# A graph kernel's merged stage: another order of its operations on ACT, DVE and PE

## What was changed

The diff changes the order of calls in the three `tail` functions and the semaphore plans that follow from it. In ACT's program logarithm and exponential of the same tile now follow each other (`rows_rstd`, the dense norm of layer 2 and the last norm), the preload of the table moves from the end of `dense_new` behind `rows_square`, and the last norm is cut in two functions, with the next rows' logarithm and exponential between them. Layer 2's steps take other places on all three engines.

```diff
@@ -424,16 +424,17 @@
         do_sem = par_sems("s_dn_out", DW)
 
         def paired(*names):
-            return [(name, g) for pair in (PAIR_A, PAIR_B) for name in names for g in pair]
-
-        R_act = Steps(sem("s_dn_ract"), paired("square", "ln", "rstd"))
+            groups = [(n,) if isinstance(n, str) else n for n in names]
+            return [(name, g) for pair in (PAIR_A, PAIR_B) for group in groups for g in pair for name in group]
+
+        R_act = Steps(sem("s_dn_ract"), paired("square", ("ln", "rstd")))
         R_dve = Steps(sem("s_dn_rdve"), paired("sum", "mean", "centered", "sumsq", "norm"))
         ds = flat(d1s)[:, 0:DW * 32].rearrange("p (g k r) -> p g k r", g=DW, k=4)
         pkr = [a.rearrange("p (r c) -> p r c", r=8) for a in pk_tiles]
         zr = [a.rearrange("p (r c) -> p r c", r=8) for a in z]
         D_pe = Steps(sem("s_dn_pe"), paired("z", "h", "c3", "v3", "gr", "gz", "gh", "gi", "c4", "v4", "out"))
-        D_act = Steps(sem("s_dn_act"), paired("z", "relu", "sq3", "ln3", "r3", "r", "zg", "n",
-                                              "sq4", "ln4", "r4", "out"))
+        D_act = Steps(sem("s_dn_act"), paired("z", "relu", "sq3", ("ln3", "r3"), "r", "zg", "n",
+                                              "sq4", ("ln4", "r4"), "out"))
         D_dve = Steps(sem("s_dn_dve"), paired("y3", "x3", "q", "a", "nx", "unx", "y4", "x4"))
 
         def turn_before(i, g):
@@ -1530,29 +1531,28 @@
                     tt(L2.dve.done("y3"), w2[g][9][:, :], w2[g][5][:, :], w2[g][8][:, :], ALU.add)
 
             def tail(i, more=True):
-                l2_flags(i)
                 dense_y3(i, PAIR_A)
                 dense_x3(i, PAIR_A)
+                l2_flags(i)
                 rows_mean(i, PAIR_B)
                 dense_new(i, PAIR_A)
                 dense_y4(i, PAIR_A)
                 rows_var(i, PAIR_B)
+                rows_norm(i, PAIR_B)
                 dense_x4(i, PAIR_A)
-                rows_norm(i, PAIR_B)
+                dense_y3(i, PAIR_B)
+                dense_x3(i, PAIR_B)
                 l2_msg(i)
-                dense_y3(i, PAIR_B)
-                l2_agg(i)
-                dense_x3(i, PAIR_B)
                 if more:
                     rows_mean(i + 1, PAIR_A)
+                l2_agg(i)
                 dense_new(i, PAIR_B)
                 dense_y4(i, PAIR_B)
-                l2_y3(i)
                 if more:
                     rows_var(i + 1, PAIR_A)
+                    rows_norm(i + 1, PAIR_A)
                 dense_x4(i, PAIR_B)
-                if more:
-                    rows_norm(i + 1, PAIR_A)
+                l2_y3(i)
             for k in G:
                 dve.wait_ge(L1.sca[k], ALL)
             rows_mean(0, PAIR_A)
@@ -1929,19 +1929,19 @@
             def tail(i):
                 dense_rows_in(i, PAIR_A)
                 dense_layer2(i, PAIR_A)
+                dense_gates(i, PAIR_A)
                 l2_rows_in(i)
-                dense_gates(i, PAIR_A)
+                dense_norm(i, PAIR_A)
                 l2_centre(i)
-                l2_var(i)
-                dense_norm(i, PAIR_A)
                 dense_rows_out(i, PAIR_A)
                 dense_rows_in(i, PAIR_B)
+                l2_var(i)
                 dense_layer2(i, PAIR_B)
                 dense_gates(i, PAIR_B)
+                dense_norm(i, PAIR_B)
                 l2_h(i)
-                dense_norm(i, PAIR_B)
+                dense_rows_out(i, PAIR_B)
                 l2_rows_out(i)
-                dense_rows_out(i, PAIR_B)
             for k in G:
                 pe.wait_ge(L1.sca[k], ALL)
             over_rounds(pe, tail, DROUNDS - 1)
@@ -2268,7 +2268,6 @@
                 for g in pair:
                     after_act(R_dve, i, "sumsq", g)
                     run(R_act.done("ln"), ds[:, g, 2, :], ds[:, g, 1, :], ACT.Ln, scale=1.0 / C, bias=eps_col[:, :])
-                for g in pair:
                     after_act(R_act, i, "ln", g)
                     after_act(R_dve, i - 1, "norm", g)
                     run(R_act.done("rstd"), ds[:, g, 3, :], ds[:, g, 2, :], ACT.Exp, scale=-0.5)
@@ -2302,16 +2300,16 @@
                 for g in pair:
                     after_act(D_dve, i, "a", g)
                     run(D_act.done("n"), wd[g][5][:, :], wd[g][4][:, :], ACT.Tanh, bias=dg_b[:, 2:3])
-                act.preload_act_table_set(LN_EXP)
 
             def dense_norm(i, pair):
                 for g in pair:
                     after_act(D_pe, i, "c4", g)
                     run(D_act.done("sq4"), wd[g][0][:, :], dps[g][0][:, :], ACT.Square)
+
+            def dense_rstd(i, pair):
                 for g in pair:
                     after_act(D_pe, i, "v4", g)
                     run(D_act.done("ln4"), wd[g][1][:, :], dps[g][1][:, :], ACT.Ln, bias=eps_col[:, :])
-                for g in pair:
                     after_act(D_act, i, "ln4", g)
                     after_act(D_dve, i, "x3", g)
                     run(D_act.done("r4"), wd[g][2][:, :], wd[g][1][:, :], ACT.Exp, scale=-0.5)
@@ -2368,28 +2366,32 @@
                     run(L2.act.done("out"), ot3[:, g, :, :], ps[g][1][:, :].rearrange("p (t k) -> p t k", t=4), ACT.Copy)
 
             def tail(i, more=True):
-                l2_pack(i)
                 dense_layer2(i, PAIR_A)
                 dense_gates(i, PAIR_A)
-                l2_rows_in(i)
+                l2_pack(i)
                 dense_new(i, PAIR_A)
                 rows_square(i, PAIR_B)
+                act.preload_act_table_set(LN_EXP)
+                l2_rows_in(i)
+                dense_norm(i, PAIR_A)
+                rows_rstd(i, PAIR_B)
+                dense_rstd(i, PAIR_A)
                 l2_square(i)
-                dense_norm(i, PAIR_A)
-                l2_rstd(i)
-                rows_rstd(i, PAIR_B)
                 dense_rows_out(i, PAIR_A)
                 dense_layer2(i, PAIR_B)
+                l2_rstd(i)
                 dense_gates(i, PAIR_B)
                 dense_new(i, PAIR_B)
                 if more:
                     rows_square(i + 1, PAIR_A)
-                l2_relu(i)
+                act.preload_act_table_set(LN_EXP)
                 dense_norm(i, PAIR_B)
                 if more:
                     rows_rstd(i + 1, PAIR_A)
+                dense_rstd(i, PAIR_B)
+                l2_relu(i)
+                dense_rows_out(i, PAIR_B)
                 l2_rows_out(i)
-                dense_rows_out(i, PAIR_B)
             for k in G:
                 act.wait_ge(L1.sca[k], ALL)
             rows_square(0, PAIR_A)
```

## What the kernel has to compute

```python
def _layernorm(x, axis=-1, eps=1e-05):
    m = jnp.mean(x, axis=axis, keepdims=True)
    v = jnp.var(x, axis=axis, keepdims=True)
    return (x - m) / jnp.sqrt(v + eps)
...
        agg = _gcn_agg(features, src, dst, n_nodes)      # layer 2
        conv_h = features - agg
        h = conv_h @ W.T + b
        return jax.nn.relu(h)
...
        r = jax.nn.sigmoid(ir + hr)                      # end of layer 3
        z = jax.nn.sigmoid(iz + hz)
        n = jnp.tanh(i_n + r * h_n)
        return (1.0 - z) * n + z * x
...
    x = _layernorm(x + _L2_gnn_ref(x, L2_gnn_W, L2_gnn_b, src, dst), axis=-1)
    x = _layernorm(x + _L3_gnn_ref(...), axis=-1)
```

## Where the time went without the edit

| what | value |
|---|---|
| median of 3 runs | 4942.6 us |
| the profiled execution | 4944.16 us, span 4942.3 us |
| busy over the whole span | PE 2667.5 us (54%), DVE 2582.6 us (52%), ACT 2276.2 us (46%), POOL 2727.3 us (55%) |
| merged stage: first to last of the 50 table loads of `dense_new` | 2457.2 to 4081.7 us, two a round |
| busy in 660 us of that stage (2700 to 3360) | PE 523.38 us, DVE 394.69 us, ACT 472.01 us, POOL 158.98 us |
| TensorE clock granted in these 660 us | 0.93 of full speed |

### Its profile

How to read it: one execution, slowest core, us unless ns; L and a number is a source line. 1 busy time by engine, 2 the same in 40 slices (tenths; PEclk the granted TensorE clock), 3 DMA queues, 4 the chain that set the end, 5 groups by cost and what they waited for, 6 DMA issues and landing times.

```text
span 4942.3 us, 44883 instructions
## 1 busy us (share of the span) xinstructions
PE 2667.5 (54%) x7624; PEld 1212.1 (25%) x7624; DVE 2582.6 (52%) x3979; ACT 2276.2 (46%) x4060; POOL 2727.3 (55%) x2605
## 2 busy tenths in 40 slices
PE   0344435544222222200287787778777775877776
PEld 0222222211111111100133333333333332323232
DVE  7677773333355555520165665556656652655554
ACT  0255542222222222210267777777777773655554
POOL 7468826777677777747612222222222206777775
PEclk9766665555555555555699999999999996988887
DMA  4245532222112121212222222222222213433331
GB/s 67 86 148 175 172 137 80 63 63 63 36 35 47 35 47 35 46 37 50 51 62 61 56 60 64 59 54 62 62 59 56 62 42 88 122 90 103 100 96 55
DMA packets 339937, 356.70 MB, mean 72 GB/s; under 512 B 202628, under 2 KB 226121, under 8 KB 339719
## 3 DMA queue, kind: packets, MB, share of 16 engines
q1 hardware_dynamic: 238450, 276.36, 18.6%
q0 software_dynamic: 82560, 78.77, 7.8%
q10 hardware_dynamic: 18836, 0.60, 0.3%
HBM read 255.40 MB, written 107.30 MB: 73 GB/s over the span
## 4 chain that ended last, share of the span: by engine, by line
PE 29%; POOL 26%; issue 17%; DVE 12%; ACT 8%; DMA 6%; ACTq 1%; SPq 0%; DVEq 0%; POOLq 0%
PE ps L1702 23%; POOL gat L886 8%; POOL T L891 4%; POOL out L891 3%; POOL d1x L882 3%; POOL d1x L886 3%; POOL eca L882 3%; ACT ksign L2074 3%; PE ps L1720 2%; POOL dli L886 2%; DMA T<-d1o 2%; DVE ksign L1047 2%; PE ps L1952 2%; DVE sc L1059 1%; DVE d1s L1103 1%
## 5 line engine op out<-in xcount | busy, mean ns | idle before, releaser
L882 POOL DMA_INDIRECT gat<-T,idx x392 | 389.4, 993 | 1178.8 <-PE ps L1902 1057.7
L882 POOL DMA_INDIRECT sc<-in_x,idxo x392 | 460.3, 1174 | 181.3 <-issue 113.1
L1702 PE MATMUL ps<-ksign,mats 128*128 128x512 f32 (+1 forms) x636 | 415.4, 752 | 142.0 <-DVE ksign L1056 98.9
L1726 PE MATMUL ps<-mats,ksign 64*128 64x64 f32 (+1 forms) x540 | 85.9, 305 | 736.5 <-DVE ksign L1047 736.5
L1047 DVE TENSOR_TENSOR ksign<-ps,ksign 128x512 f32<-128x512 f32 (+1 forms) x208 | 141.6, 687 | 610.7 <-ACT ksign L2074 609.8
L1720 PE MATMUL ps<-mats,pk 128*128 128x128 f32 x536 | 118.9, 385 | 557.5 <-DVE pk L1047 285.2
L2074 ACT ACTIVATE ksign<-ps 128x512 f32<-128x512 f32 (+1 forms) x301 | 179.6, 597 | 512.3 <-PE ps L1702 277.8
L882 POOL DMA_INDIRECT d1x<-X,idx x196 | 206.1, 1052 | 182.8 <-DMA d1x<-H 123.4
L882 POOL DMA_INDIRECT eca<-M,idx x196 | 188.4, 961 | 146.4 <-DMA M<-dn 79.9
L1726 PEld LDWEIGHTS ps<-mats,ksign 64*128 64x128 f32 (+1 forms) x540 | 63.4, 185 | 821.7 <-issue 617.4
L891 POOL DMA_INDIRECT T<-ot,sst x204 | 198.3, 972 | 106.9 <-issue 58.8
(11 more groups left out here) (449 smaller groups left out, 7531.8 us busy)
## 6 DMA issues: line engine op xcount, KB each, us to landing
mk<-MK SPq DMA_DIRECT2D x152, 256.0 KB, 3.6
T<-d1o SPq DMA_DIRECT2D x32, 805.7 KB
dn<-T SPq DMA_DIRECT2D x100, 257.8 KB
d1x<-in_x SPq DMA_DIRECT2D x32, 781.2 KB
out<-sc SPq DMA_DIRECT2D x100, 250.0 KB
M<-dn SPq DMA_DIRECT2D x51, 266.0 KB, 10.9
sc<-EAT SPq DMA_DIRECT2D x25, 512.0 KB
d1r<-RW SPq DMA_DIRECT2D x25, 512.0 KB, 4.0
```

Source lines behind the costliest of these rows:

```text
L882: pool.indirect_dma_start(out=dest, out_offset=None, in_=table, in_offset=bass.IndirectOffsetOnAxis(ap=index, axis=0)).then_inc(done, 16)
L1702: m = pe.matmul(dest, lhsT, rhs, start=(k == 0), stop=(k == len(parts) - 1))
L1726: m = pe.transpose(dest[:, rows * t:rows * (t + 1)], a[0:rows, blk[t]], ident[0:rows, 0:rows])
```

## Timing with the edit

Change in run time: +1.9%.

The changed kernel takes 5035.73 us, the median of 4 runs (5033.86 to 5043.92), against 4943.18 us for the kernel before beside it: ratio 1.0191, 95% interval 1.0174 to 1.0209. That is 92.6 us more. The two profiled executions differ by 99.8 us (spans 5042.1 and 4942.3 us).

What follows compares the result with a forecast made beforehand. No engine was taken as full: the merged stage's 25 rounds were bound by the latency of half A plus half B. About -6 and +10 us gave +4 us a round, 95 us over 25: 5035 us, range 4970 to 5090.

Steps and rivals of the forecast that it cites:

- half B 10 us longer: Merged stage, tile pair B: DVE's and PE's queues, layer 2's variance, last transposes and products after idle time, together about +10 us.
- cold products saved: Half A on PE: some products no longer run cold, counted without an own figure within the about -6 us.
- Half A: Merged stage, tile pair A: shorter waits, output path and gates' start, against about 1.1 us for row copies, together about -6 us.
- the earlier gates: Half A: per-tile logarithm and exponential, and layer 2's rows behind the gates, start the gates about 1 us earlier.
- DVE's queue ahead of q: Half B on DVE: message 2.4, row means 2.8 and aggregation 3.8 us stand between x3 and q, delaying q about 5 us.
- PE's product behind the variance: Half B on PE: layer 2's product, 4.2 us in all, holds the output transposes by about 2 us.
- layer 2's last transposes: Half B on PE: they stand ahead of the next rows and cost 0.5 us.
- The clock after idle time: Half B on PE: products after a longer idle time cost 1 us.
- The front of half B: Start of half B on PE: layer 2's variance before the layer product costs 1.4 us.
- The strongest way to a faster kernel: Message and scans mostly overlap the gates; half B loses some 3.5 us, round falls 2.5: 4880 us; faster by over 0.2%: 0.12.

## Afterwards

### Why the prediction was right, and where its terms were off

**The outcome.** The kernel became slower because layer 2's operations in half B of the merged stage (the stretch of a round that works on tile pair B) now stand in front of the dense tiles' chain in the engines' in-order queues: on DVE ahead of the gates, on PE between the last variance and the output transposes, and to a smaller part, read from the timeline alone, on ACT. Put back in their old places, with all else of the change kept, the kernel took 4924.95 us against 5035.73 changed and 4940.72 before. The prediction was 5035 us, from "half A 6 us shorter, half B 10 us longer, 25 times". Measured by the starts of the halves: 5.4 us shorter and 9.7 us longer. The mechanism held in both halves; some terms did not have their sizes and made up for each other. Below, x3 is DVE's scaling that ends layer 2's norm in the dense tiles, q its first operation of the gates (it takes a gate's product from PE), x4 the scaling that ends the last norm, and "rows in" and "output" are PE's transposes at a half's start and end.

- **The nearness of the number is in part luck.** 4.3 us a round make 102.5 us over 24 rounds. The first half A, for which the prediction had no term, took 30.41 us in place of 44.59, since ACT, on top of what every half A gained, no longer waits 7.08 us for layer 2's gathered rows ahead of the first dense tiles. Together that is 88.3 us from the first rows in to the last, and the whole rose by 92.6 us. In the prediction's own sum 25 rounds of 4 us are 100 us, not 95, and 95 us on top of 4942.6 are 5038 us, not 5035; half A's written terms add up to 5.2 us, the rest of its 6 being "cold products saved" without a figure.
- **Half A, forecast -6 us, measured -5.4.** PE's wait for layer 2's square and layer 2's variance, which stood ahead of the last norm's centring, went: 3.7 us forecast, and q to the centring took 6.60 us in place of 9.41 on the mean, 2.8 us less. For the logarithms and exponentials of layer 2 that left the output path, 1.6 us were forecast; from the centring to the next rows it took 8.21 us in place of 9.49, 1.3 us less. For the earlier gates 1 us was forecast; rows in to x3 took 8.82 us in place of 10.32, 1.5 us less. The forecast was read from a half A of 36.6 us, where 16 of 24 took 34.0, which made it a little large.
- **DVE's queue ahead of q, forecast +5 us, measured +6.7 from x3 to q.** Layer 2's message, the next rows' means and layer 2's scans now run one after another there, 9.3 us without a gap (3107.91 to 3117.21), where DVE had 4.2 us between x3 and q. The forecast was too small because two waits for ACT had no term: 0.98 us for layer 2's exponential ahead of the message, and 0.55 us ahead of the second tile's x3. Layer 2's logarithms and exponentials had left half A's output path, a gain that was forecast; that they would land in half B ahead of the gates was not. They also make q's own input ready 6.64 us after x3, where q had begun 5.50 us after it, a delay that DVE's longer queue hides. Two scans cut to one column (the sum along the edges left out) took 51 us off the changed kernel (2.2 us a round) and nothing off the kernel before. That shows the mechanism for the scans; for the message and the means it is read from the timeline. The Trainium skill, page "PSUM — Partial Sum Buffer", section "Engine vs sequencer instructions", says that ScalarE's and VectorE's queues are strict FIFO and that matmuls start in program order. By that rule the trace agrees: q's last input was there when its product on PE ended at 3111.64, and DVE began q only behind the scans, at 3117.21, 5.57 us later.
- **PE's product behind the variance, forecast +2 us and 0.5 for layer 2's last transposes, measured +3.2 from x4 to the next rows.** Right in kind: the product's 4.1 us now stand between the last variance and the output transposes. In the kernel before, layer 2's product, last sum and rows out made late as in the change, with message and scans left early, cost 135 us: half B rose by 4.7 us, 2.3 of them between the centring and x4, where the products ran at half pace, and 2.5 behind x4. In the changed kernel the product moved back ahead of the centring, alone, gave only 24 us.
- **The clock after idle time, forecast +1 us, was the term with more in it than its size.** In the changed kernel PE stood 9.05 us and its next products took 2.05 and 1.91 us where they had taken 1.10 and 1.02; from 3123.2 to 3129.2 us the granted clock was 0.59 of 2.4 GHz, so most of the stretch was at the 1.2 GHz level. Centring to x4 took 6.84 us in place of 5.19. This term ties the other two together. Moving the product back gave 24 us, cutting the scans 51, both 124, which is 49 us more than the sum; with both the granted clock over 1500 us of the stage was 0.99, with the product moved back alone 0.94. The 49 us are near what the clock cost with the product moved back alone: half B took 39.87 us on the mean and 37.95 where the clock stayed, 1.9 us a round, an estimate of 48 us over 25 rounds. The Trainium skill, page "TensorE: Matmul & The Clock Gate", section "HAM oscillation — how this bites in real kernels", describes waits between bursts of matmuls that bring the clock to half rate, so that the next burst starts cold. The trace agrees in the changed kernel, where the product after 9.05 us of waiting took 2.05 us. With the product moved back it agrees in part: after the same wait of 2.76 us the first pair of matmuls took 2.05 us in one round of three, 1.64 us in the next (and the pair behind it 2.07), and 1.10 us in the third.
- **The front of half B, forecast +1.4 us for layer 2's variance ahead of the layer's product, is the step that failed.** From rows in to x3 half B became 0.9 us shorter (1.1 on the mean). The variance itself costs about what was forecast: in the changed kernel the layer's product begins 2.94 us after the rows in half B and 1.56 us in half A, where no variance stands there. What had no term is the gain of the same stretch. PE comes to the rows after 0.69 us of idle time in place of 2.20 and 1.74, the rows' transposes take 1.39 us in place of 1.94 and the layer's first product 1.02 us in place of 2.05; and the first tile's logarithm to x3 takes 1.38 us in place of 2.19, as its exponential no longer waits for the other tile's logarithm. The prediction had credited this gain to half A alone.
- **The strongest way to a faster kernel** was, in the prediction, that message and scans would mostly overlap the gates. DVE had only 1.5 us of idle time between x3 and q for their 6.2 us (2.4 and 3.8 us in the prediction), so most of their length stayed on the path.

What stays open: how the 111 us of layer 2's places split among the queues of DVE, PE and ACT. DVE's and PE's parts don't add, as the 24, 51 and 124 us show; ACT's place for layer 2's logarithm and exponential was not put back alone. Open is also why the clock falls in two rounds of three after the same wait.

### What to carry to other kernels

Ahead of moving an operation, lay its length against the idle time of the new place in the engine's timeline, and read which operation stands behind it in the queue: work that fills a wait in one place costs its whole length in another. Look also at what the move takes away: in the kernel before, layer 2's product filled the time in which TensorE would have waited for the centring's input; made late there, it left 4.16 us idle, and the centring took 2.04 us in place of 1.10. Follow a step to where it lands as well: what left one half's path stood ahead of the gates in the other. Undo such moves in pairs as well as one by one, since here one edit gave 24 us, the other 51 and both 124.

### What the runs showed of the hardware

- After the same 2.76 us of idle time, TensorE's products ran at full pace in one round, at half pace from the start in another and from within the first pair of matmuls (1.64 us) in the third, in a regular cycle (half B 37.95, 41.25, 40.4 us). The half pace held over the six pairs of matmuls that followed, about 12 us (2551.01 to 2562.77), though PE was busy all that time: 11.99 us of the 12 from 2551 to 2563, at a granted clock of 0.50.
- In the changed kernel with the product moved back, the granted clock was 0.94 over 1500 us with 2.76 us of idle time ahead of the product, and 0.99 with 0.65 us, when the scans were cut as well. In the kernel before it was 0.93 over the same stretch, and 0.88 with layer 2's product late and 4.16 us of idle time ahead of the centring. These are means over whole rounds, which hold other waits too.
- A scan of 64x512 takes 1.28 us on DVE and one of 64x1 0.22 us.
